# Criss-cross attention: slots of x, layouts of q, k and y, and where the column half's probabilities are turned

### What is the reference?

```python
# x: (8, 512, 96, 96) float32, one image b per core; wq, wk: (64, 512); wv: (512, 512)
q = jnp.einsum('bchw,oc->bohw', x, wq) + bq[None, :, None, None]
k = jnp.einsum('bchw,oc->bohw', x, wk) + bk[None, :, None, None]
v = jnp.einsum('bchw,oc->bohw', x, wv) + bv[None, :, None, None]
att_h = jax.nn.softmax(jnp.einsum('bchw,bcgw->bwhg', q, k), axis=-1)
out_h = jnp.einsum('bcgw,bwhg->bchw', v, att_h)
att_w = jax.nn.softmax(jnp.einsum('bchw,bchg->bhwg', q, k), axis=-1)
out_w = jnp.einsum('bchg,bhwg->bchw', v, att_w)
return gamma[0] * (out_h + out_w) + x
```

### What was edited?

`x_in` gives way to ten slots of one block each (five in `arrivals`, `qk_line`, and four in the last quarter of the room for `qk`), taken in turn, and x is loaded six units ahead of the mix in place of five. q and k lie column by column in `qk`, so that the column half writes them in one run and uses q where it lies; the row half gathers q and k of its four rows on ACT. y, the x that is loaded for the last addition, and the output lie in groups of four rows (`g w j`), the host's arrays too. In the column half and the first two row units the probabilities are turned by `pe.transpose` into the score bank and copied out by DVE; after that DVE turns them in blocks of 32 as before. The projection does its eight products with the high part first, then the four with the low part. The orders on ACT and DVE change a little: ACT does the exponentials before the splits, DVE stages k after `take_column`.

```diff
-    AHEAD = 5
+    AHEAD = 6
     EARLY = 3
     FIRST = 2
     BLOCK = 32
     HALF = P // 2
+    SLOTS = 6
+    TAIL = 4
...
-    x_blocks = x.rearrange("(k p) h w -> p k (h w)", p=P)
+    x_blocks = x_grp.rearrange("(k p) g w j -> p k (g w j)", p=P)
...
-        x_in = arrivals[:, 0:KT * UP].rearrange("p (k n) -> p k n", k=KT)
...
+        def chunk(t, k):
+
+            return (t if t == 0 else t - EARLY) * KT + k
+
+        def chunk_at(n):
+
+            return (0 if n < KT else n // KT + EARLY), n % KT
+
+        x_slots = ([arrivals[:, s * UP:(s + 1) * UP] for s in range(SLOTS - 1)] + [qk_line[:, :]]
+                   + [qk[:, (COLS - TAIL + s) * UP:(COLS - TAIL + s + 1) * UP] for s in range(TAIL)])
+        x_slot, chunk_before = [], []
+        filled = [-1] * len(x_slots)
+        for n in range((COLS - EARLY) * KT):
+            free = range(len(x_slots)) if chunk_at(n)[0] <= COLS - TAIL else range(SLOTS)
+            s = min(free, key=lambda s: filled[s])
+            x_slot.append(s)
+            chunk_before.append(filled[s])
+            filled[s] = n
...
+        def y_by_group(line):
+            return y_bank[line][:, 0:KT * L].rearrange("p (k g j) -> p k g j", k=KT, j=LINES)
...
-            return y[:, :, :].rearrange("p k (h w) -> p k h w", w=W)[:, :, :, line]
-
-        def by_columns(t, unit):
-
-            return t.rearrange("p (h w) -> p w h", w=W)[:, unit * LINES:(unit + 1) * LINES, :]
+            return y[:, :, :].rearrange("p k (g w j) -> p k g w j", w=W, j=LINES)[:, :, :, line, :]
+
+        def y_row(row):
+            return y[:, :, group(row // LINES)].rearrange("p k (w j) -> p k w j", j=LINES)[:, :, :, row % LINES]
+
+        def by_rows(t, g):
+
+            return t.rearrange("p (w h) -> p h w", h=H)[:, g * LINES:(g + 1) * LINES, :]
...
             def load_x(t, k):
 
-                if t >= 1:
-                    before = t - 1 if t > EARLY + 1 else 0
-                    sp.wait_ge(*x_split(before, k))
-                sp.dma_start(x_in[:, k, :], x_col_blocks[:, k, t * UP:(t + 1) * UP]).then_inc(x_arrived[k], 16)
+                n = chunk(t, k)
+                if chunk_before[n] >= 0:
+                    sp.wait_ge(*x_split(*chunk_at(chunk_before[n])))
+                sp.dma_start(x_slots[x_slot[n]], x_col_blocks[:, k, t * UP:(t + 1) * UP])\
+                  .then_inc(x_arrived[x_slot[n]], 16)
...
+                    if t + AHEAD < COLS - 2:
                         load_x(t + AHEAD, j)
-                    if t + AHEAD == COLS + 1:
+                    elif COLS - 2 <= t + AHEAD - 1 < COLS:
+                        load_x(t + AHEAD - 1, j)
...
+            def project_hi(t, k):
+
+                if t >= 2 and k == 0:
+                    pe.wait_ge(qk_out, t - 1)
+                for n, w in enumerate([wqk_hi, wqk_lo]):
+                    if t == 0 and k == 0:
+                        pe.wait_ge([wqk_hi_done, wqk_lo_done][n], 1)
+                    if n == 0:
+                        pe.wait_ge(x_hi_done, t * KT + k + 1)
+                    mm = pe.matmul(qk_ps[t % 2], w[:, k, :], x_hi[:, k, :], start=(k == 0 and n == 0), stop=False)
+                mm.then_inc(x_hi_used, 1)
+
+            def project_lo(t, k):
+
+                pe.wait_ge(*x_split(t, k))
+                pe.matmul(qk_ps[t % 2], wqk_hi[:, k, :], x_lo[:, k, :], start=False, stop=(k == KT - 1))\
+                  .then_inc(proj_done, 1)
...
-                    pe.wait_ge(exp_done, unit_before(u) + 1)
+                    pe.wait_ge(turn_done if unit_before(u) < COLS + 2 else exp_done, unit_before(u) + 1)
...
-                    q_over_k = qk_line[:, line] if u < COLS else qk[:, row_pixels((u - COLS) * LINES + j, 1)]
+                    q_over_k = qk[:, (u * LINES + j) * L:(u * LINES + j + 1) * L] if u < COLS else qk_line[:, line]
...
+            def turn(u):
+
+                if u == 0:
+                    pe.wait_ge(ident_made, 1)
+                pe.wait_ge(probs_done, u + 1)
+                for j in range(LINES):
+                    mm = pe.transpose(scores_of[u][:, j, :], probs_of[u][:, j, :], ident[:, :])
+                mm.then_inc(turn_ps_done, 1)
...
+                if t + 1 > 2:
+                    turn(t + 1)
                 scores(t + 2)
                 if t + 3 < COLS:
-                    project(t + 3)
+                    for k in range(KT):
+                        project_hi(t + 3, k)
+                    for k in range(KT):
+                        project_lo(t + 3, k)
...
-                act.activation(by_columns(qk[:, :], t), qk_ps[t % 2].rearrange("p (w h) -> p w h", h=H), ACT.Identity,
-                               bias=bqk_col).then_inc(qk_out, 1)
+                act.activation(qk[:, t * UP:(t + 1) * UP], qk_ps[t % 2], ACT.Identity, bias=bqk_col).then_inc(qk_out, 1)
...
-                act.copy(y_column(line), y_tile(line)).then_inc(odd_y_out, 1)
+                act.copy(y_column(line), y_by_group(line)).then_inc(odd_y_out, 1)
...
-                act.copy(k_line[0:CQK, :], qk[CQK:P, group(g)]).then_inc(row_staged, 1)
+                if g == 0:
+                    act.wait_ge(*x_split(COLS - 1, KT - 1))
+                act.copy(qk_line[:, :].rearrange("p (j w) -> p j w", w=W), by_rows(qk[:, :], g))
+                act.copy(k_line[0:CQK, :].rearrange("p (j w) -> p j w", w=W), by_rows(qk[CQK:P, :], g))\
+                   .then_inc(row_staged, 1)
...
-                dve.tensor_copy(qk_line[:, :].rearrange("p (w h) -> p w h", h=H), by_columns(qk[:, :], t))
-                dve.tensor_copy(k_line[0:CQK, :].rearrange("p (w h) -> p w h", h=H), by_columns(qk[CQK:P, :], t))\
-                   .then_inc(column_staged, 1)
+                dve.tensor_copy(k_line[0:CQK, :], qk[CQK:P, t * UP:(t + 1) * UP]).then_inc(column_staged, 1)
...
+                if u < COLS + 2:
+                    dve.wait_ge(turn_ps_done, u + 1)
+                    dve.tensor_copy(turned_of[u][:, :, :], scores_of[u]).then_inc(turn_done, 1)
+                    return
...
-                row = y[:, :, row_pixels(line - W, 1)]
+                row = y_row(line - W)
```

More of the change, by code:

```diff
@@ L22, with build @@
 P = 128
-def build(nc, x, x_cols, x_pix, wqk_t, bqk, wv_t, bv, gamma, out):
-    C, H, W = x.shape
+def build(nc, x_cols, x_pix, x_grp, wqk_t, bqk, wv_t, bv, gamma, out):
+    C, W, H = x_cols.shape
     CQK = wqk_t.shape[1] // 2
@@ L41, in build @@
     HALF = P // 2
+    SLOTS = 6
+    TAIL = 4
     TERMS = 3
     assert H == W and 2 * CQK == P and C % P == 0 and W % LINES == 0 and UP <= 512 and LINES == KT == 4
-    x_blocks = x.rearrange("(k p) h w -> p k (h w)", p=P)
+    x_blocks = x_grp.rearrange("(k p) g w j -> p k (g w j)", p=P)
     x_col_blocks = x_cols.rearrange("(k p) w h -> p k (w h)", p=P)
-    out_blocks = out.rearrange("(k p) h w -> p k (h w)", p=P)
+    out_blocks = out.rearrange("(k p) g w j -> p k (g w j)", p=P)
     wv_tiles = wv_t.rearrange("(k p) c -> p k c", p=P)
@@ L66, in build @@
             arrivals = sb("arrivals", [P, KT * C], F32, columns_only)
-            qk_line = sb("qk_line", [P, UP], F32, columns_only)
             probs_turned_odd = sb("probs_turned_odd", [L, LINES, L], F32, columns_only)
             probs_odd = sb("probs_odd", [L, LINES, L], F32, columns_only)
+            ident = sb("ident", [L, L], F32, columns_only)
+            x_turned_last = sb("x_turned_last", [L, C], F32, columns_only)
         wv_hi = sb("wv_hi", [P, KT, C], F32R)
@@ L73, in build @@
         y_lo = sb("y_lo", [P, KT, UP], F32R)
-        sb("beyond_columns", [P, KT * C + 3 * UP - 2 * KT * UP])
-        x_in = arrivals[:, 0:KT * UP].rearrange("p (k n) -> p k n", k=KT)
-        wqk_raw = arrivals[:, KT * UP:KT * (UP + P)].rearrange("p (k c) -> p k c", k=KT)
+        sb("beyond_columns", [P, KT * C + 2 * UP + C + L - 2 * KT * UP])
         wv_raw = arrivals[:, :].rearrange("p (k c) -> p k c", k=KT)
@@ L85, in build @@
         qk = sb("qk", [P, PIX])
+        wqk_raw = y[:, 0, (EARLY + 1) * UP:(EARLY + 1) * UP + KT * P].rearrange("p (k c) -> p k c", k=KT)
         x_early = [None] + [y[:, :, t * UP:(t + 1) * UP] for t in range(1, EARLY + 1)]
         k_line = sb("k_line", [P, UP])
-        x_turned = sb("x_turned", [L, TURNED, C])
+        qk_line = sb("qk_line", [P, UP])
+        x_turned = sb("x_turned", [L, TURNED - 1, C])
         probs_even = sb("probs_even", [L, LINES, L])
@@ L121, in line_before, with turned_slot, turned_line_before, turned_fills @@
             return next((n for n in range(line - 1, -1, -1) if y_bank[n] is y_bank[line]), None)
+        def turned_slot(line):
+            return line % TURNED if line < W + 2 * LINES else line % (TURNED - 1)
+        def turned_line_before(line):
+            return next((n for n in range(line - 1, -1, -1) if turned_slot(n) == turned_slot(line)), None)
+        def turned_fills(line):
+            return sum(turned_slot(n) == turned_slot(line) for n in range(line + 1))
+        def x_turned_of(line):
```

(117 more changed lines are left out.)

### What does the profiler show before the change?

One profiled execution on the slowest core, in us unless ns is written; L12 is line 12 of the kernel. 1 busy time (PEld: TensorE's weight loads), 2 busy tenths in 40 slices (PEclk: granted clock), 3 DMA queues, 4 the chain that ended last, 5 costly groups with the idle time before them and its releaser, 6 DMA issues.

```text
span 535.8 us, 12555 instructions; the slowest of 8 cores (521.5 to 535.8 us)
## 1 busy us (share of the span) xinstructions
PE 465.7 (87%) x4896; PEld 440.2 (82%) x4896; DVE 364.6 (68%) x875; ACT 230.1 (43%) x677; POOL 197.4 (37%) x197
## 2 busy tenths in 40 slices
PE   3789668766976796869799999999999999999997
PEld 3668667755965696769699999999999999999997
DVE  4788576766876786985566676777766676777633
ACT  4566655745674665653133322233333322333210
POOL 0664424445353532625133333333333333333331
PEclk9798779779788977788899999999999999999999
DMA  7856596578569753842757667666676667666655
GB/s 191 212 163 173 131 230 150 144 181 191 144 172 205 185 151 92 216 133 75 212 169 200 188 190 202 184 201 210 200 201 200 186 193 203 182 205 209 195 155 183
DMA packets 62683, 96.51 MB, mean 180 GB/s; under 512 B 6304, under 2 KB 43680, under 8 KB 62624
## 3 DMA queue, kind: packets, MB, share of 16 engines
q1 hardware_dynamic: 62624, 95.71, 65.2%
HBM read 76.81 MB, written 18.87 MB: 179 GB/s over the span
## 4 chain that ended last, share of the span: by engine, by line
PE 71%; DMA 14%; DVE 6%; SPq 3%; ACT 3%; issue 2%; DVEq 0%; ACTq 0%
PE v_ps L324 38%; PE y_ps L307 16%; DMA arrivals<-x_cols 11%; PE y_ps L278 7%; PE score_bank L295 6%; PE v_ps L307 3%; ACT qk L391 2%; SPq L205 1%; SPq L193 1%; DVE probs_turned_even L513 1%; DMA x_turned<-x_pix 1%; DMA y<-x 1%; DVE qk_line L489 1%; DMA small<-gamma 1%; DVE k_line L490 1%
## 5 line engine op out<-in xcount | busy, mean ns | idle before, releaser
L611 POOL TENSOR_TENSOR y_lo<-y,y_hi 128x384 fp32r<-128x384 f32 x96 | 96.7, 1008 | 189.8 <-ACT y_hi L431 187.2
L324 PE MATMUL v_ps<-y_hi,wv_hi 128*128 128x384 f32 x384 | 133.8, 348 | 4.0 <-DVE y L538 4.0
L324 PE MATMUL v_ps<-y_lo,wv_hi 128*128 128x384 f32 x384 | 129.6, 338 | 0.0
L324 PE MATMUL v_ps<-y_hi,wv_lo 128*128 128x384 f32 x384 | 129.1, 336 | 0.0
L431 ACT CAST y_hi<-y 128x384 fp32r<-128x384 f32 x96 | 49.0, 513 | 170.2 <-PE v_ps L324 166.6
L603 POOL TENSOR_TENSOR x_lo<-arrivals,x_hi 128x384 fp32r<-128x384 f32 x80 | 79.9, 1014 | 101.9 <-ACT x_hi L387 101.8
L513 DVE STREAM_TRANSPOSE probs_turned_even<-probs_even 32x128 f32<-32x128 f32 x315 | 94.5, 300 | 3.9
L307 PEld LDWEIGHTS y_ps<-probs_turned_even,x_turned 96*64 96x64 f32 x1856 | 81.1, 141 | 15.6 <-issue 12.5
L307 PE MATMUL y_ps<-probs_turned_even,x_turned 96*64 96x96 f32 x1856 | 88.7, 254 | 5.6 <-DVE y L531 3.7
L531 DVE TENSOR_TENSOR y<-y_ps,y 128x384 f32<-128x384 f32 x96 | 53.3, 558 | 45.6 <-PE y_ps L307 38.7
L324 PEld LDWEIGHTS v_ps<-y_hi,wv_hi 128*128 128x128 f32 x384 | 72.6, 189 | 7.2 <-DVE y L538 4.3
(11 more groups left out here) (54 smaller groups left out, 622.0 us busy)
## 6 DMA issues: line engine op xcount, KB each, us to landing
x_turned<-x_pix SPq DMA_DIRECT2D x192, 192.0 KB, 3.7
y<-x SPq DMA_DIRECT2D x24, 768.0 KB, 6.3
out<-y SPq DMA_DIRECT2D x46, 384.0 KB, 3.4
arrivals<-x_cols SPq DMA_DIRECT2D x84, 192.0 KB, 4.9
y<-x_cols SPq DMA_DIRECT2D x12, 192.0 KB, 6.6
arrivals<-wv_t SPq DMA_DIRECT2D x4, 256.0 KB, 5.1
out<-y SPq DMA_DIRECT2D x4, 192.0 KB, 1.9
arrivals<-wqk_t SPq DMA_DIRECT2D x1, 256.0 KB, 3.3
```

The lines of the kernel that those rows point to most:

```text
L324: mm = pe.matmul(v_ps[m][:, 0:UP], w[:, k, m * P:(m + 1) * P], ys[:, k, :], start=(k == 0 and n == 0), stop=(k == KT - 1 and n == TERMS - 1))
L611: pool.tensor_tensor(y_lo[:, k, :], y[:, k, group(g)], y_hi[:, k, :].bitcast(F32), ALU.subtract)\
```

### How long did it take before?

| | |
|---|---|
| time, median of 2 runs | 534.77 us (534.56 to 534.98) |
| profiled execution: its time, and the span of its slowest core | 537.62 us, 535.8 us |
| spans of the eight cores | 521.5 to 535.8 us |
| busy share of the span | PE 87%, PEld 82%, DVE 68%, ACT 43%, POOL 37% |
| moved | 96.51 MB, mean 180 GB/s |
| column half, chain at 132 to 140 us | 12 projection matmuls in 3.82 us |
| row half, chain at 270 to 295 us | 24 `values` matmuls 4.20 us, 64 mix records 2.79 us, 8 score records 0.68 us |
| row half, from one unit's mix to the next | 270.78 us to 282.82 us to 294.87 us |

### Faster or slower?

Slower: a run takes 11.7% more time than it did.

The kernel after takes 599.94 us (median of 11 runs, 592.41 to 605.38) beside 534.94 us before: a ratio of 1.117, 95% interval 1.111 to 1.1229. It is 65 us slower. The profiled execution took 603.97 us, its slowest core 602.2 us.

The account below looks back on a forecast made before the run. The prediction took the late arrival of x to bound the column half and PE the row half. 33 us saved (1.6 us on some 21 units) and 1 us lost: 534.8 - 33 + 1 gives 503 us, range 488 to 519.

Parts of the forecast that it names:

- 33 us saved in the column half: Column half: a unit takes 7.1 us against 8.7, so 1.6 us on some 21 steady units, 33 us.
- The row half I leave unchanged: Row half: PE is busy all 100 us of 350 to 450, so nothing changes, at most 2 us lost.
- The sum: Whole kernel: 534.8 - 33 + 1 gives 503 us, with a column-half unit of 8.7 us before and 7.1 after.
- Ten slots take that latency away: Column half: ten quarter-unit slots, filled two units before their split, remove waits for x of 6.46 and 5.72 us.
- The turning becomes one copy and a few short matmuls: Column half: nine DVE instructions, 2.7 us a unit, become one PSUM copy (about 0.6) and some 0.4 on PE.
- Strided adds fit in idle time: Row half: strided adds on DVE and two strided copies on ACT fit in idle time, at most 2 us lost.
- The rival that the forecast named: Column half: transfers near their limit, more slots only lengthen them, unit near 8.4 us; about 535 us, within 2% chance 0.05.
- Its other half: Row half: strided adds hold PE's banks 0.3 us in each row group, within the case of about 535 us.
- perhaps a little: Column half: writing y in runs of four, where a strided copy takes 0.911 us on ACT, gains a little, unsized.

### Why was the prediction wrong?

The forecast was 503 us: 33 us saved in the column half, and 1 us lost in a row half otherwise left as it was. Measured were 599.94 us. The main cause is one slot less for `x_turned` in the row half, put into effect through the order of the issuing queue, and it cost about 102 us. Shown both ways: the kernel after with only the load of x for a group's last addition (the rest load) moved ahead of a turn's last x_turned load takes 502.4 us, and the kernel before with only the fifth slot taken away in the row half takes 638.85 us instead of 536.79 us.

- **"The row half I leave unchanged", with at most 2 us lost: the step that failed.** The sum put it at 1 us; it cost 103. The reading behind it was right, PE was busy all 100 us of 350 to 450; but the argument counted busy time on PE, DVE and ACT and never looked at the issuing queue or at how many slots `x_turned` keeps. With five slots the last x_turned load of a turn waits for a mix of the same turn; with four it waits for the first mix of the next, and the rest load, next in the queue, waits with it: it is issued 9.31 us after the group's first store, where it was 2.04 us. That closes a loop, in one group: first mix 0.83 + issue 0.34 + load 6.72 + output 0.63 + twelve value matmuls 3.82 + scores 0.68 + 24 value matmuls 4.19 = 17.2 us, where PE's own work is 12.05 us. Over 24 groups the mean is 16.4 us: the row half went from 290.1 to 392.7 us.
- **TensorE's clock adds to it.** In that group PE stood idle for 3.56 us, waiting for the load; the twelve value matmuls behind the wait took 3.82 us, 0.318 us each, at a mean granted clock of 0.58. The next 24 took 4.19 us, 0.175 us each, at 1.00. So the wait is followed by matmuls near the 1.2 GHz level in place of 2.4. From 400 to 500 us the mean granted clock is 0.90, where it was 1.00 from 350 to 450 us before. Behind other waits the twelve took 2.96 to 4.21 us, against 2.1 at the full clock (half of the 4.19): by estimate the clock is 20 to 50 of the 103 us, and the waits themselves are the rest. The Trainium skill, "TensorE: Matmul & The Clock Gate", section "What's actually happening", has the clock set by how busy the array was of late; the trace agrees.
- **"33 us saved in the column half": right in size, in part by luck.** The value matmuls are reached 36 us earlier (209.55 against 245.70 us), and a unit takes 7.28 us where 7.1 was forecast; it took 9.3 us in that stretch before (18.56 us for two), not the 8.7 of the sum. With the row half repaired the kernel takes 502.4 us, the 503 of the sum. The terms behind it were others than the forecast's: the turning, counted as a gain, was a loss, the reordering of ScalarE, not priced at all, took back about 10 us, and the loads alone, by what they gave without the reordering, were worth more than the whole 33.
- **"Ten slots take that latency away": right, but not the only cure in the change.** The change also moved the splits of x on ScalarE behind the exponentials. With the rest load moved ahead and both cures undone the kernel takes 533.67 us, a ratio to before of 0.9998: the layouts, the turning on TensorE and the other reorderings together give nothing that can be told from zero. With the early loads alone it takes 491.63 us, with the new order alone 501.79 us, with both 502.4 us. So the early loads give 42 us alone, the new order 32 us alone, and on top of the early loads the new order takes back 8 to 11 us (the two kernels ran on different chips, and the 491.63 is one execution). The traces put this loss at two DVE instructions on the path: from 80 to 180 us the copy of k takes 0.87 us on average in the new order and 0.39 in the old, the division 1.34 and 0.83 to 0.94. That POOL's splits beside them make the difference is argued, not shown.
- **"The turning becomes one copy and a few short matmuls": right in work, wrong in sign.** DVE's nine instructions of 0.300 us went, yet with the rest load moved ahead turning on DVE is 10.7 us faster (491.73 against 502.4 us). The traces agree with this reason: the chain with the turning on DVE has no piece of DVE from 100 to 120 us, so that the 2.7 us were off the path, while turning on TensorE puts the division ahead of the next scores in PE's fixed order. With it the unit is this loop: first mix 0.83, DVE's copy of y 0.56, k copy 0.88, reciprocal 0.19, division 1.34, turning 0.53, scores 0.68, projection 1.42 + 0.70, with 0.15 us of hand-overs 7.28 us.
- **"Strided adds fit in idle time": right.** They grew from 0.558 to 0.87 us, and PE stayed busy all 160 us of 300 to 460 once the load was moved.

The rival that the forecast named, transfers already near their limit, did not hold: from 120 to 160 us they went from 165 to 209 GB/s. Its other half, strided adds that hold PE, did not hold either.

### What carries over to other kernels?

Slots are counted against the order of the queue that fills them: with one slot less a load may wait for the next turn of the loop, and everything behind it in the queue waits too, however little it has to do with that buffer. Before a part is called unchanged, list what each queue and engine waits for there, in order, and not only how busy it is. Where one trial undoes a cure and nothing changes, look for a second cure of the same wait in the change before calling the first worthless.

### What did the runs show of the hardware that was not expected?

- A division on DVE with both inputs in SBUF, 96x384, took 0.554 us on average in the column half of the kernel before, with no POOL split beside it, and 1.34 us where a POOL split had begun 0.07 us earlier; the split takes 1.00 us. The Trainium skill, "SBUF — State Buffer", section "Who interferes with whom", has a DVE instruction with two SBUF inputs contend with a GpSimd instruction that reads SBUF; the trace agrees, with about 0.8 us lost.
- Writing y in runs of four float32 (16 bytes) instead of single ones 384 bytes apart took ACT's copy out of PSUM, 128x384, from 0.911 to 0.478 us, a gain the forecast had put at "perhaps a little". The other way round, an add that reads and writes y in steps of 16 bytes took 0.865 us instead of 0.558. The Trainium skill, "SBUF — State Buffer", section "Door 1: The DMA port swizzle", tells of 16-byte lines of SBUF within which accesses run at full rate, with a penalty for each step to another line; both numbers agree in direction.
